# The shifted-window attention loop of a hybrid network in three overlapping stages

### What does this kernel compute?

```python
x = x + _L0_conv_ref(_gn(x), ...)        # retention, 8 heads: first loop
x = x + _L1_conv_ref(_gn(x), ...)        # quantised 3x3 convolution: first loop
t = _to_tokens(x)
t = t + _L2_attn_ref(_ln_t(t), ...)      # gated windowed sum: second loop
t = t + _L2_ffn_ref(_ln_t(t), ...)       # 16 experts, best 2 of each token
t = t + _L3_attn_ref(_ln_t(t), ...)      # third loop
t = t + _L3_ffn_ref(_ln_t(t), ...)       # graph attention as a gate of 4 experts
...
# _L0_conv_ref: the row sums of the retention
qk = jnp.einsum('bhqd,bhkd->bhqk', qr, kr) * mask[None]
den = jnp.clip(jax.lax.stop_gradient(jnp.abs(qk)).sum(-1, keepdims=True), 1.0, 50000.0)
qk = qk / den
out = jnp.einsum('bhqk,bhkd->bhqd', qk, vr).transpose(0, 2, 1, 3)
...
# _L3_attn_ref: 4 heads of 32, windows of 32 tokens, shifted by 16
x = jnp.roll(x, -shift, axis=1)
qkv = xw @ w_qkv.T + b_qkv
sim = jnp.einsum('bwphd,bwqhd->bhwpq', q, k) * scale
sim = sim + rel_pos[:, idx][None, :, None]
sim = jnp.where(mask[None, None], -jnp.inf, sim)
probs = jax.nn.softmax(sim, axis=-1)
out = jnp.einsum('bhwpq,bwqhd->bwphd', probs, v)
out = out @ w_out.T + b_out
out = jnp.roll(out, shift, axis=1)
...
# _L3_ffn_ref: the features of every node, and sums over 524288 edges by destination
h = (x_flat @ W_gat).reshape(M, HEADS, NUM_EXPERTS)
denom = jax.ops.segment_sum(ee, dst, num_segments=M)
```

### What does the change do?

In the first loop TensorE does the row sums of the round before (`norm`) ahead of the side work and of `mix`, right behind the scores. The third loop becomes ten turns: in each, one image enters (gather, first layer norm, projections), one attends (softmax blocks, counting), and the one before it leaves (last two softmax blocks, output projection, second layer norm, features). Every step has its slot among the eight blocks of a turn, on every engine. The scores use queries in four zero-padded tiles of 128 rows (`q_of`), one for each head, where each head had its 32 rows; the zeros are written once by GpSimd. The weighting and adding of the gathered rows moves from VectorE to GpSimd, which gathers the first image ahead of its all-reduce of the counts. New tiles lie in the arena's lower part; the scores of a block share one bank. The helpers `center`, `normalise`, `squares`, `logs` and `roots` are those of the second loop.

```diff
@@ -83,7 +83,7 @@
 SHRINK = 2.0 ** -62
 ROUND = 12582912.0
 QMAX = 127.0
-VECG, HEAD_OPS, TAIL_OPS, VEC2, VECB, VECC, VECF = 5, 7, 17, 12, 4, 22, 41
+VECG, HEAD_OPS, TAIL_OPS, VEC2, VECB, VECC, VECF = 5, 7, 17, 12, 4, 22, 40
 
...
+        COUNT_AT = ((0,), (1,), (2,), (3, 4), (), (5, 6, 7), (8,), ())
+
+        def leaving(h):
+
+            return banks[:, 1 + 2 * h, :]
...
         x_next = L2["h0"][:, 0:L]
+        x_entered = [arena[:, n * L:(n + 1) * L] for n in range(2, 4)]
+        q_of = arena[:, 6 * L:10 * L].rearrange("p (j n) -> p j n", j=WHEADS)
+        k_all = L2["qkv"][:, 0:L]
+        values_of = [v2, arena[:, 10 * L:11 * L].rearrange("p (b n) -> p b n", b=BLOCKS)]
+        xc_entered, sq_entered = (arena[:, n * L:(n + 1) * L] for n in range(4, 6))
...
+            def load_next(m):
+                sp.wait_ge(ln_src, entered(m - 1))
+                sp.dma_start(x_next, image(last_dram, m)).then_inc(x2_in, 16)
+
             for dst, name in ((m1, "m1"), (m2, "m2")):
                 sp.dma_start(dst, t_in[name]).then_inc(w2_in, 16)
             sp.dma_start(x_next, image(last_dram, 0)).then_inc(x2_in, 16)
-            with sp.Fori(0, IMAGES - 1) as b:
-                sp.wait_ge(ln_src, b * 2 + (IMAGES + 1))
-                sp.dma_start(x_next, image(last_dram, b + 1)).then_inc(x2_in, 16)
+            for m in (1, 2):
+                load_next(m)
+            with sp.Fori(0, IMAGES - 3) as turn:
+                load_next(turn + 3)
+                store_last(turn)
+            for b in range(IMAGES - 3, IMAGES):
                 store_last(b)
...
 
-            pool.wait_ge(cnt_step, 1)
-            pool.partition_all_reduce(counts_max[:], counts[:], P, bass.bass_isa.ReduceOp.max).then_inc(cnt_step, 1)
-
-
-            pool.wait_ge(x2_in, 16 * IMAGES + 16)
-            with pool.Fori(0, IMAGES) as b:
-                pool.tensor_copy(rows_now, pair_row[:, bass.ds(b, 1), :].rearrange("p a j -> p (a j)"))\
+            def gather_made(m):
+                weight = pair_weight[:, bass.ds(m, 1), :].rearrange("p a j -> p (a j)")
+                pool.tensor_copy(rows_now, pair_row[:, bass.ds(m, 1), :].rearrange("p a j -> p (a j)"))\
                     .then_inc(rows_copied, 1)
-                pool.wait_ge(rows_copied, b + (IMAGES + 1))
-                pool.wait_ge(ln_src, b * 2 + (IMAGES - 1))
-                take_wait(place_step, 0, b * 2 + 2 * IMAGES)
+                pool.wait_ge(rows_copied, m + (IMAGES + 1))
+                since(pool, made_turned, m * 2)
+                take_wait(place_step, 0, m * 2 + 2 * IMAGES)
                 for j in range(PAIRS):
                     pool.indirect_dma_start(made[:, j, :], None, slot_out_dram[:, :], bass.IndirectOffsetOnAxis(
                         rows_now[:, j:j + 1].bitcast(U32), 0)).then_inc(made_in, 16)
-                pool.wait_ge(made_in, b * (16 * PAIRS) + 16 * PAIRS)
-                take_wait(place_step, 0, b * 2 + (2 * IMAGES + 1))
+                pool.wait_ge(made_in, m * (16 * PAIRS) + 16 * PAIRS)
+                take_wait(place_step, 0, m * 2 + (2 * IMAGES + 1))
+                pool.wait_ge(place_step, m * 2 + (2 * IMAGES + 3))
+                pool.tensor_tensor(made, made, weight.unsqueeze(2).broadcast_to([P, PAIRS, C]), ALU.mult).then_inc(made_summed, 1)
+                pool.wait_ge(made_summed, m * 2 + 1)
+                pool.tensor_tensor(made[:, 0:BLOCKS], made[:, 0:BLOCKS], made[:, BLOCKS:PAIRS], ALU.add)\
+                    .then_inc(made_summed, 1)
+
+            pool.wait_ge(x2_in, 16 * IMAGES + 16)
+            pool.wait_ge(pairs_placed, IMAGES + 1)
+            pool.memset(arena[:, 6 * L:10 * L], 0.0).then_inc(zero_ready, 1)
+            gather_made(0)
+            pool.wait_ge(cnt_step, 1)
+            pool.partition_all_reduce(counts_max[:], counts[:], P, bass.bass_isa.ReduceOp.max).then_inc(cnt_step, 1)
+            with pool.Fori(0, IMAGES - 1) as turn:
+                gather_made(turn + 1)
 
@@ -1104,13 +1143,13 @@
                         score(b, r + 1)
                     if head and r + 1 == ROUNDS:
                         score(b + 1, 0)
-                    beside(b, r, attend, head, tail, fresh)
-                    if attend:
-                        mix(b, r)
                     if attend and r:
                         norm(b, r - 1)
                     if tail and r == 0:
                         norm(b - 1, ROUNDS - 1)
+                    beside(b, r, attend, head, tail, fresh)
+                    if attend:
+                        mix(b, r)
 
             head_mean(0)
...
+            def turn_made(m):
+                pe.wait_ge(made_summed, m * 2 + 2)
+                since(pe, wv_ready, m * 2)
                 for k in range(BLOCKS):
-                    last = pe.transpose(banks[:, 4 + k // 4, (k % 4) * P:(k % 4 + 1) * P], made[:, k, :], ident[:])
+                    last = pe.transpose(banks[:, 6 + k // 4, (k % 4) * P:(k % 4 + 1) * P], made[:, k, :], ident[:])
                     if k % 4 == 3:
                         last.then_inc(made_turned, 1)
...
+            def project_window(m, s):
+                pe.wait_ge(rolled, m * 2 + 2)
+                for h in range(HALVES):
+                    if s:
+                        pe.wait_ge(wqk_ready, m * 4 + (h + 1))
+                    pe.matmul(banks[:, 6 + h, :], wqkv[:, s * P:(s + 1) * P], L2["xr"][:, halves(h)],
+                              start=True, stop=True).then_inc(wqk_mm, 1)
+
...
-                for k in range(4):
-                    similarity(k)
+
+            def similarity(b, k):
+                if k == 0:
+                    pe.wait_ge(wqk_ready, b * 4 + 4)
+                since(pe, sim_biased, b * BLOCKS + k)
+                for j in range(WHEADS):
+                    last = pe.matmul(banks[:, 0, j * P:(j + 1) * P], q_of[:, j, k * P:(k + 1) * P],
+                                     k_all[:, k * P:(k + 1) * P], start=True, stop=True)
+                last.then_inc(sim_mm, 1)
+
+            def turn_weights(b, k):
+                pe.wait_ge(sim_norm, b * BLOCKS + (k + 1))
+                since(pe, pt_ready, b * BLOCKS + k)
+                for j in range(WHEADS):
+                    last = pe.transpose(banks[:, 2, j * P:(j + 1) * P], sc[:, k % 2, j, :], ident[:])
+                last.then_inc(pt_turned, 1)
+
+            def weigh_values(b, s, k):
...
+            def window_turn(b, s, leave, attend, enter):
+
+                for k in range(BLOCKS):
+                    if k >= 2 and attend:
+                        weigh_values(b, s, k - 2)
+                    if k < 2 and leave:
+                        weigh_values(b - 1, 1 - s, k + 6)
+                    if k and attend:
+                        turn_weights(b, k - 1)
+                    if k == 0 and leave:
+                        turn_weights(b - 1, BLOCKS - 1)
+                    if attend and k + 1 < BLOCKS:
+                        similarity(b, k + 1)
+                    if enter:
+                        if k == 0:
+                            turn_made(b + 1)
+                        if k == 1:
+                            mean_enter(b + 1, 1 - s)
+                        if k == 3:
+                            var_enter(b + 1)
+                        if k >= 6:
+                            project_window(b + 1, k - 6)
+                    if leave:
+                        if k == 2:
+                            project_back(b - 1)
+                        if k == 3:
+                            mean_leave(b - 1)
+                        if k == 5:
+                            var_leave(b - 1)
+                        if k == 7:
+                            features(b - 1)
+                    if attend:
+                        for n in COUNT_AT[k]:
+                            count_next(b, n)
+                if enter:
+                    project_values(b + 1)
+                    similarity(b + 1, 0)
+
+            window_turn(-1, 1, False, False, True)
+            window_turn(0, 0, False, True, True)
+            with pe.Fori(0, IMAGES // 2 - 1) as pair:
+                for s in range(2):
+                    window_turn(pair * 2 + (s + 1), 1 - s, True, True, True)
+            window_turn(IMAGES - 1, 1, True, True, False)
+            window_turn(IMAGES, 0, True, False, False)
 
             pe.wait_ge(bound_step, 1)
             pe.transpose(banks[0:GH, 7, 0:P], bound[:, 0, :], ident[:]).then_inc(bound_step, 1)
...
+            def take_window(m, s):
+                for h in range(HALVES):
+                    act.wait_ge(wqk_mm, m * 4 + (2 * s + h + 1))
+                    if s:
+                        last = act.activation(k_all[:, halves(h)], banks[:, 6 + h, :], ACT.Identity, bias=bqk[:, 1:2])
+                    else:
+                        for j in range(WHEADS):
+                            r = slice(WDIM * j, WDIM * (j + 1))
```

(173 more changed lines are left out.)

193 lines of the change are left out of this document (60 added, 133 removed).

### What does the profiler show before the change?

How to read it: one execution, slowest core, us unless ns; L and a number is a source line. 1 busy time by engine, 2 the same in 40 slices (tenths; PEclk the granted TensorE clock), 3 DMA queues, 4 the chain that set the end, 5 groups by cost and what they waited for, 6 DMA issues and landing times.

```text
span 4457.6 us, 50144 instructions
## 1 busy us (share of the span) xinstructions
PE 3106.7 (70%) x13839; PEld 1486.1 (33%) x13839; DVE 2726.4 (61%) x3869; ACT 1704.1 (38%) x3327; POOL 1457.7 (33%) x1280
## 2 busy tenths in 40 slices
PE   1898898889846637760566676757877877766648
PEld 0222222222213326650344444413333433333322
DVE  2677787778737779999455555403443543544467
ACT  0687787778845525540333433321111111000000
POOL 0111121111003459990322111154435445454500
PEclk9999999999966659995666666678988988888868
DMA  6544324442211227670111001010100100000014
GB/s 210 137 128 119 82 80 118 131 120 51 78 57 62 75 101 231 204 218 16 33 34 30 24 24 35 28 41 20 22 24 20 26 17 18 12 4 3 3 47 179
DMA packets 247333, 319.22 MB, mean 72 GB/s; under 512 B 52300, under 2 KB 183436, under 8 KB 246680
## 3 DMA queue, kind: packets, MB, share of 16 engines
q1 hardware_dynamic: 217496, 296.77, 22.0%
q0 software_dynamic: 29696, 20.97, 2.8%
HBM read 170.95 MB, written 146.67 MB: 71 GB/s over the span
## 4 chain that ended last, share of the span: by engine, by line
PE 29%; another core or an unknown queue 13%; issue 11%; DVE 10%; POOL 5%; ACT 2%; DMA 2%; DVEq 0%; SPq 0%; POOLq 0%; ACTq 0%
PE banks L1388 10%; POOL arena L874 4%; PE banks L1266 2%; PE banks L1379 2%; PE banks L1328 2%; PE banks L1373 2%; PE banks L1279 1%; PE banks L1234 1%; DVE arena L2283 1%; DVE arena L2331 1%; DVE mx L2333 1%; POOL sorted_dram L861 1%; PE banks L1299 1%; DVE arena L2054 1%
## 5 line engine op out<-in xcount | busy, mean ns | idle before, releaser
L1388 PE MATMUL banks<-arena 128*128 128x512 f32 (+1 forms) x1920 | 793.3, 561 | 187.2 <-DVE arena L2433 120.8
L2433 DVE TENSOR_TENSOR arena<-arena,banks 128x1280 f32<-128x1280 f32 x320 | 465.8, 1485 | 659.9 <-remote 418.9
L1388 PEld LDWEIGHTS banks<-arena 128*128 128x128 f32 x1920 | 388.8, 205 | 650.5 <-issue 504.8
L1990 DVE TENSOR_TENSOR keys<-banks,arena 128x512 f32<-128x512 f32 x512 | 317.8, 683 | 110.6 <-PE banks L959 70.3
L783 POOL TENSOR_TENSOR pool_spare<-pool_spare 128x1 f32<-128x1 f32 x54 | 15.8, 293 | 1093.4 <-DVE edges_now L2398 647.8
L1990 DVE TENSOR_TENSOR arena<-banks,arena 128x512 f32<-128x512 f32 x512 | 318.1, 682 | 88.6 <-PE banks L959 67.5
L906 POOL DMA_INDIRECT arena<-src_dram,edges_now x336 | 317.4, 945 | 105.7 <-issue 105.7
L906 POOL DMA_INDIRECT arena<-dst_dram,edges_now x336 | 317.0, 943 | 102.4 <-issue 102.4
L874 POOL TENSOR_TENSOR arena<-arena 128x256 f32<-128x256 f32 x144 | 337.1, 2374 | 22.1 <-ACT arena L1700 22.0
L1567 ACT ACTIVATE arena<-arena 128x512 f32<-128x512 f32 x512 | 285.6, 618 | 146.9 <-PE banks L982 77.9
L2235 DVE TENSOR_TENSOR keys<-keys 128x2048 f32<-128x2048 f32 x132 | 340.2, 2617 | 2.3
(11 more groups left out here) (391 smaller groups left out, 5772.1 us busy)
## 6 DMA issues: line engine op xcount, KB each, us to landing
sorted_dram<-zeros SPq DMA_DIRECT2D x8, 8192.0 KB, 27.2
arena<-in_w SPq DMA_DIRECT2D x150, 384.0 KB, 4.0
arena<-parts_dram SPq DMA_DIRECT2D x192, 128.0 KB, 5.1
experts_dram<-keys SPq DMA_DIRECT2D x64, 256.0 KB
keys<-experts_dram SPq DMA_DIRECT2D x8, 2048.0 KB, 8.5
parts_dram<-nodes SPq DMA_DIRECT2D x16, 768.0 KB, 3.3
slot_out_dram<-arena SPq DMA_DIRECT2D x40, 256.0 KB, 4.4
arena<-sorted_dram SPq DMA_DIRECT2D x150, 64.0 KB, 3.3
```

Source lines behind the costliest of these rows:

```text
L1388: last = pe.matmul(banks[:, bank, 0:part.shape[1]], ohl[:, s, t, :], part, start=False, stop=False, skip_group_check=True)
L1990: dve.tensor_tensor(p_slots[r % 2][:, j, :], banks[:, j, :], table[:, PER_GROUP * g + j, at:at + HALF], ALU.mult).then_inc(masked, 1)
L2433: dve.tensor_tensor(rh[:, t % RH], oha[:, s, t:t + 1, :].broadcast_to([P, VALS, NB]), vals[:, t, :].unsqueeze(2).broadcast_to([P, VALS, NB ...
```

### What were the times without the change?

| | |
|---|---|
| time, median of 3 runs | 4465.54 us (4437.65 to 4472.52) |
| the profiled execution's own time | 4459.42 us, span 4457.6 us |
| TensorE busy in the span | 3106.7 us (70%) |
| VectorE busy | 2726.4 us (61%) |
| ScalarE busy | 1704.1 us (38%) |
| GpSimd busy | 1457.7 us (33%) |
| third loop, from the timeline of 100 us windows | about 2100 to 2880 us |
| first loop: ScalarE's absolute values (L1567), idle ended by the row sums (L982) | 77.9 and 85.1 us, in two groups of 512 |
| VectorE's weighting and adding of gathered rows (L2306, L2307), seven images | 16.0 and 8.6 us |

### What was expected?

Order, through hand-overs, was taken to bound the third loop, and VectorE a turn after the change; 170 us there, 20 for the first gather and 5 in the first loop made 4465 - 195 = 4270 us, range 4205 to 4340.

### Did it help?

New time over old: 0.9842, so faster.

The kernel after takes 4382.02 us (4369.19 to 4400.27, ten runs) against 4451.76 us for the kernel before in the same comparison: a ratio of 0.9842, with a 95% interval of 0.9820 to 0.9864. That is 70 us faster, where 195 were forecast, and outside the forecast range. The profiled execution has a span of 4399.0 us, 58.6 less than the one of before.

What follows compares the result with a forecast made beforehand.

Steps and rivals of the forecast that it cites:

- 384 were forecast: Third loop: six turns at 64 us each, 384 us in all.
- hand-overs bounded the old loop: Third loop before: no engine fills an image's 91.8 us; VectorE waits 72.7 and ScalarE 214.8 us in 600.
- the new order takes them away: Third loop: images entering and leaving between a third's softmax blocks remove the order bound; 734 us become 564, giving back 170.
- VectorE would set the turn: Third loop: VectorE sets a turn, 44 us of work an image and about 50 with chained waits.
- 14 us on top for everything else: Third loop: a turn put at 64 us against VectorE's about 50, for uneven in-order slots and a serial end.
- The end of a turn: Third loop: query and key copies, values and first score run serially; part of the 64 us turn, no separate size.
- The sums of the gathered rows: Third loop: products that go from VectorE to GpSimd take 3.5 us an image off VectorE's about 47.5.
- padded scores would cost TensorE perhaps 10 us a turn: Third loop: padded scores cost TensorE perhaps 10 us more a turn at the low clock, against a clock that should rise.
- Entry, first, last and exit turns: Third loop: the turns outside the six full ones take about 180 us together.
- The first gather beside VectorE's key work: Before the third loop: the first gather moves to where GpSimd is idle and VectorE busy, for some 20 us.
- The row sums behind the scores: First loop: ScalarE's absolute values wait for row sums; TensorE, nearly full, does the same work in another order: 5 us.
- The strongest way to a slower end: Third loop: in-order engines wait on each other every slot; 90 us turns, about 830 us, near 4540 us; slower 0.03.

Runs made afterwards that it cites:

- short end: Kernel after with the leaving image's features ahead of the key projection and queries copied in one wide tile a half: ratio 0.9756 to the kernel before.
- few counts: Kernel after with 15 of the 16 counting products of every chunk left out in the third loop: 4350.69 us in one run.

### Why the gain was 70 us and not 195

The main cause: a full turn of the new loop (one image enters, one attends, one leaves) takes 88.0 us and not 64, since its waits pass through VectorE, ScalarE, TensorE and GpSimd in turn and no engine's own work sets it. VectorE works 48.7 us of it and waits 39.3, hardly less than the 42.3 us it waited in an image before. The six full turns took 528 us where 384 were forecast; that is 144 us, about as much as the whole miss in the third loop (forecast 190 us with the early gather, measured 51.7).

**That hand-overs bounded the old loop: right; that the new order takes them away: wrong.** In five images of the kernel before, of 92.6 us each, VectorE was busy 50.3 and TensorE 64.6. After the change ScalarE waits 7.8 us of 600 for one layer norm's centred halves and nothing for the other's, where it had waited 214.8. But its wait for the scores that the exponentials read rose from 84.6 to 246.0 us. The waits that the forecast named went, and others took their place.

**That VectorE would set the turn, with 14 us on top for everything else: wrong, and this is the step that failed.** VectorE's work was forecast at 44 us, about 50 with chained waits; it was busy 48.7, since part of its work became slower (below). The 14 us are what the turn was to have beside that, and the waits are 39.3. The forecast also left out the sum for TensorE. The row of the profile before that it started from had TensorE busy 72.6 of 100 us at a granted clock of 0.63, or 66.6 an image, already more than the 64 us of its turn, and it expected 10 more for the padding. The clock rose from 0.63 to 0.73 and TensorE was busy 65.5 us a turn. Leaving out one thing at a time shows what the waits hold:

- The end of a turn. Query copies on ScalarE, key projection, features of the leaving image and values on TensorE follow each other while VectorE waits 15.1 us a turn. With the features ahead of the key projection and the query copies wide, a turn fell from 88.0 to 80.5 us on average: by 5.1 to 6.2 us in five turns, and by 16.1 in one from which the wait for the gather went as well. The forecast had named this stretch as serial and gave it no time of its own.
- TensorE's queue. What another engine waits for stands behind what was queued ahead: the products that count edge keys, which no step of an image needs, are 16.3% of the chain of waits in the six turns. With 15.0 us a turn of them left out, a turn fell to 81.1 us on average. Three turns lost the wait for the gather with it and fell by 9.4 to 12.8 us; the other three fell by 2.1 to 4.1. So TensorE's work counts, but for a small part of its length when it alone is cut.
- The sums of the gathered rows, moved to GpSimd. Forecast as 3.5 us a turn off VectorE. With a plain load in place of the gather, leaving the sums out took a turn from 84.6 to 79.9 us. VectorE's work of spreading the edge keys, two products a chunk, went from 1.45 and 0.86 us with the plain load to 1.22 and 0.69 without the sums, and VectorE's busy time fell by 3.7 us a turn. The Trainium skill, GPSIMD Engine Reference, section 1 (Specifications), says that GpSimd's SBUF interfaces are shared with VectorE, with contention for VectorE instructions that have two SBUF inputs. The spreads have two, and this trace agrees: one pair took 5.76 us beside GpSimd's products, where 1.22 + 0.69 is the rule without them. So by these figures that part of the change gave nothing to the turn; no run put the sums back on VectorE.
- The gather. VectorE waited 48.5 us in five of six turns for something that the profile puts to a remote source, and with a plain load of the same size the wait was gone. Most of it was replaced by a wait for the same product, so it is worth 3.4 us a turn.

With a plain load, a short end and few counts at once the turn was 71.6 us; the three had given 17.8 us singly and gave 16.4 together. Had one engine set the turn, leaving out work of the others would have given nothing; here each of the four gave something. That the two sums are so near is partly luck, as two of the single gains hold waits for the gather that the plain load takes away as well. In the sixth turn, which has no gather, the short end gave 5.1 us, the few counts 4.1 and all at once 14.2, there with a granted clock of 0.84 against 0.75 to 0.77. Even then VectorE waited 22.3 us of the 71.6 on average, more than the 14 of the forecast. What those waits are was not taken apart.

**That padded scores would cost TensorE perhaps 10 us a turn and the clock would rise: right.** The scores take 81.5 us of six turns where they took 20.1 in six images, 10.2 us more each, and the granted clock went from 0.63 to 0.73. A product of 128 padded rows occupies TensorE for 212 ns, one of 32 rows occupied it for 52. The Trainium skill, TensorE: Matmul & The Clock Gate, Part 3 (Packing small matmuls), says that products with few rows can run side by side in one array. The trace agrees: a single product lasts about as long in both kernels (366 ns before, 383 after), and the busy time of one differs by a factor of four. What the forecast did not see is that these microseconds lie partly on the path: of the chain of waits the scores took 17.6 us in five images before, 3.5 each, and take 51.0 in six turns, 8.5 each. No run took the padding back, so what it costs the turn is not shown.

**Entry, first, last and exit turns, 180 us forecast: right in sum.** They took 27.3 + 71.9 + 76.8 = 176 us; the forecast had no terms for the parts.

**The first gather beside VectorE's key work, 20 us: about right.** From the end of the key tables to the first scores' product went from 53.5 to 27.3 us, 26 us less, but VectorE's key work became 5.5 us longer with GpSimd active beside it (2288 to 2458 ns for its main product from 2009 to 2100 us). This is read from the two traces; no run took the early gather back alone.

**The row sums behind the scores, 5 us: right in direction, too small.** With that order alone in the old kernel the time fell from 4471.02 to 4445.87 us, a ratio of 0.9942 (0.9921 to 0.9963). The first loop itself was 10 us shorter there, and 14.5 in the full change, since ScalarE's absolute values wait half as long for the slots that the row sums free; TensorE went from 893.6 to about 947 us busy in 1000. That TensorE was nearly full was the argument for 5 us, and it still had room. The rest of the 25 us is not explained.

**The strongest way to a slower end** named turns of 90 us from in-order engines that wait on each other. The turns came out almost so, 88.0 us, but the loop it gave for them, 830 us, does not follow from them: six turns of 90 us and the forecast's own 180 us for the rest make 720. The loop took 704.1 us against 755.8 before, so even turns of this length were a gain, since entry, first and last turns together take 176 us.

### What carries over to other kernels?

When a loop is split into stages with slots on in-order engines, the busiest engine's time is only the lower bound of a turn; sum every engine, not only the one that seems to bound it. Write the chain of one whole turn, from a block's first product back to the same block, through every engine's queue, and look above all at its last slot, where a new image's first result is needed by the next turn. That one engine's wait for another is gone does not show that the loop is faster: compare the sum of its waits, here 42.3 us an image before and 39.3 a turn after. Work that is moved to an idle engine can slow what runs beside it. And what one part of a turn is worth, measured alone, can hold another part's wait: look at each turn, not only at the mean.

### What did the runs show of the hardware that was not expected?

While GpSimd issued its gather of 16 indirect transfers, signals of TensorE's products came late in the second half of it. In the turn at 2570 us the products' records end at 2584.90 to 2589.32 us, and the records of their five signals stand at 2597.33 to 2597.57 us, all within 0.24 us, just after the gather's last landing at 2596.2 us; in the other four full turns with a gather VectorE waited in the same way, 7.5 to 9.9 us. In the turn without a gather, and with a plain load of as many bytes, these waits do not occur. A gather alone does not bring them: with the short end of the turn one of the five gathers passed without such a wait, and with 15 of 16 counting products left out three did. What holds the signals, or whether the products themselves ran late, the records do not tell.
